# Late attention added to stored feed-forward units by accumulating transfers

### What is the reference?

```python
xn = layernorm(x)                                   # x: 2 x 4096 x 4096, f32
q = einsum('bse,edh->bsdh', xn, Wq) + bq            # 32 heads of 128
k = einsum('bse,edh->bsdh', xn, Wk) + bk            # 8 heads, repeated 4 times
v = einsum('bse,edh->bsdh', xn, Wv) + bv            # 8 heads, repeated 4 times
scores = einsum('bsdh,bseh->bsde', q, k) / sqrt(128)
att = einsum('bsde,bseh->bsdh', softmax(scores), v) # reshaped to 4096 columns
y = einsum('bsd,od->bso', xn, weight) + bias + lora # 4096 x 4096
out = x + att + y
```

### Which lines change?

The scratch tensor, the Z jobs and their order are gone. Every unit is stored straight to the output. For the 44 early units, GpSimd issues an accumulating transfer that adds the attention from on-chip memory to the unit's rows in the output, once the attention of that half is complete and the unit's store has landed. The 17 early units of half 0 are issued two at a time behind the weight loads from slice 20 on; the 27 of half 1 are issued behind the last weight load. The 20 late units are still summed on VectorE. The unit buffers are loaded three units ahead instead of two jobs ahead. The build of a query block on VectorE is done in step 4h + 8 instead of 4h + 6.

```diff
+ACC_FROM = 20
 def step_plan():
-    first = 2 * NPRE
-    jobs = [("U", u, False) for u in range(first)]
-    waiting = [[u for u in range(first) if u % 2 == half] for half in range(2)]
+    at_step = []
     ready_from = [31 + LAG + 2, 63 + LAG + 2]
-    ...
+    late_from = [64, 65]
+    done = 2 * NPRE
+    for n in range(STEPS + 1):
+        upto = min(64, 2 * NPRE + (G0 + n * (G1 + G2) + G1) // 33) if n < STEPS else 64
+        at_step.append(list(range(done, upto)))
+        for u in range(done, upto):
+            if n >= ready_from[u % 2]:
+                late_from[u % 2] = min(late_from[u % 2], u)
+        done = upto
+    return at_step, late_from
...
# SyncE
-            def job_load(k): ...
-            def job_store(k): ...
+            def unit_turn(u):
+
+                if late[u]:
+                    sy.wait_ge(s_add, adds[u])
+                else:
+                    sy.wait_ge(s_fev, u + 1)
+                sy.dma_start(out=out_d[u], in_=jb[u % NBUF][:]).then_inc(s_js[u % NBUF], 16)
+                w = u + NBUF - 1
+                if NBUF <= w < 64:
+                    sy.wait_ge(s_js[w % NBUF], 16 * (w // NBUF))
+                    sy.dma_start(out=jb[w % NBUF][:], in_=xr_d[w]).then_inc(s_jl[w % NBUF], 16)
...
-                sy.wait_ge(s_js[i], 16 * len(range(i, len(jobs), NBUF)))
+                sy.wait_ge(s_js[i], 16 * (64 // NBUF))
+            sy.wait_ge(s_acc, 16 * late.count(False))
# GpSimd
+            def add_attention(u):
+
+                if u is not None:
+                    j, half = u // 8, u % 2
+                    g.wait_ge(s_att, 32 * (half + 1))
+                    g.wait_ge(s_js[u % NBUF], 16 * (u // NBUF + 1))
+                    g.dma_start(out=out_d[u], in_=att[:, j * TPC + half * 512:j * TPC + (half + 1) * 512],
+                                accum_op=ALU.add).then_inc(s_acc, 16)
+
+            early = [[u for u in range(half, 64, 2) if not late[u]] for half in range(2)]
             for h in range(NH):
                 if h < 3:
                     g.wait_ge(s_v, 2 * (5 + h))
                 else:
                     g.wait_ge(s_fu, 2 * (h - 2))
                 g.dma_start(out=ring[h % 3][:], in_=wall[16 + h]).then_inc(s_w[h % 3], 16)
+                if h >= ACC_FROM:
+                    for _ in range(2):
+                        add_attention(early[0].pop(0) if early[0] else None)
+            for u in early[0] + early[1]:
+                add_attention(u)
# VectorE
-            def late_sum(k): ...
...
-                if n % 4 == 2 and 0 <= (n - 6) // 4 < 16 and n >= 6:
-                    q_block((n - 6) // 4)
+                if n % 4 == 0 and n >= 8 and (n - 8) // 4 < 16:
+                    q_block((n - 8) // 4)
```

More of the change, by code:

```diff
@@ L88, in build @@
     scr_b = nc.dram_tensor("scr_b", [8, P], F32, kind="Internal").ap()
-    scr_y = nc.dram_tensor("scr_y", [64, P, 512], F32, kind="Internal").ap()
     top = {"at": (nc.sbuf_base + 31) // 32 * 32}
@@ L178, in build @@
         s_js = [sem(f"js{i}") for i in range(NBUF)]
+        s_acc = sem("acc")
         s_bst = sem("bst")
@@ L212, in build @@
         s_S, s_ST, s_AV, s_mt = sem("S"), sem("ST"), sem("AV"), sem("mt")
[L214 to L218, removed]
+        at_step, late_from = step_plan()
+        late = [u >= late_from[u % 2] for u in range(64)]
+        adds = [sum(late[:u + 1]) for u in range(64)]
         block = ctx.enter_context(nc.Block())
@@ L240, in _ @@
                 sy.dma_start(out=stage[q % 4][:], in_=wq_d[q]).then_inc(s_sg[q % 4], 16)
[L242 to L255, removed]
+            def unit_turn(u):
+                if late[u]:
+                    sy.wait_ge(s_add, adds[u])
                 else:
                     sy.wait_ge(s_fev, u + 1)
-                    sy.dma_start(out=scr_y[u], in_=jb[k % NBUF][:]).then_inc(s_js[k % NBUF], 16)
+                sy.dma_start(out=out_d[u], in_=jb[u % NBUF][:]).then_inc(s_js[u % NBUF], 16)
[3 more added lines that the diff above has]
+                    sy.dma_start(out=jb[w % NBUF][:], in_=xr_d[w]).then_inc(s_jl[w % NBUF], 16)
             def s_side(hh):
@@ L282, in st_side @@
                              in_=scr_k[rows].rearrange("(i a) j d -> (a j) i d", i=4)).then_inc(s_k2[hh % 2], 16)
[L284 to L292, removed]
+            for u in range(2 * NPRE):
+                unit_turn(u)
             s_side(0)
@@ L300, in _ @@
                     st_side((n - LAG + 4) // 4)
[L301 to L306, removed]
+                for u in mine:
+                    unit_turn(u)
             for i in range(NBUF):
-                sy.wait_ge(s_js[i], 16 * len(range(i, len(jobs), NBUF)))
+                sy.wait_ge(s_js[i], 16 * (64 // NBUF))
+            sy.wait_ge(s_acc, 16 * late.count(False))
         @block.gpsimd
@@ L707, in xa_evac, with unit @@
                                     ALU.mult).then_inc(s_xaev, 1)
-            def unit(k):
-                u, late = jobs[k][1:]
+            def unit(u):
                 h, half = u // 2, u % 2
                 v.wait_ge(s_fu, u + 1)
-                v.wait_ge(s_jl[k % NBUF], 16 * (k // NBUF + 1))
-                v.scalar_tensor_tensor(jb[k % NBUF][:], bank(6 + half), fb[:, h:h + 1], jb[k % NBUF][:],
+                v.wait_ge(s_jl[u % NBUF], 16 * (u // NBUF + 1))
+                v.scalar_tensor_tensor(jb[u % NBUF][:], bank(6 + half), fb[:, h:h + 1], jb[u % NBUF][:],
                                        ALU.add, ALU.add).then_inc(s_fev, 1)
-                if late:
+                if late[u]:
                     v.wait_ge(s_fev, u + 1)
@@ L719, in unit @@
                     j = h // 4
-                    v.tensor_tensor(jb[k % NBUF][:], jb[k % NBUF][:],
+                    v.tensor_tensor(jb[u % NBUF][:], jb[u % NBUF][:],
                                     att[:, j * TPC + half * 512:j * TPC + (half + 1) * 512],
                                     ALU.add).then_inc(s_add, 1)
[L724 to L737, removed]
             q_weights(0, 10)
@@ L788, in _ @@
             k_block(0)
-            k = 2 * NPRE
             for n, mine in enumerate(at_step):
@@ L801, in _ @@
                         m_block(2 * tile)
-                for _ in mine:
-                    job(k)
-                    k += 1
+                for u in mine:
+                    unit(u)
                 if n % 8 == 2 and 1 <= n // 8 <= 8:
                     m_block(2 * (n // 8) - 1)
-                if n % 4 == 2 and 0 <= (n - 6) // 4 < 16 and n >= 6:
-                    q_block((n - 6) // 4)
+                if n % 4 == 0 and n >= 8 and (n - 8) // 4 < 16:
+                    q_block((n - 8) // 4)
                 if n % 4 == 1 and n // 4 + 1 < 16:
@@ L819, in _ @@
                                     ALU.mult).then_inc(s_att, 1)
-            for _ in tail:
-                job(k)
-                k += 1
     return nc
```

### Where does the old version spend its time?

One profiled execution on the slowest core, in us unless ns is written; L12 is line 12 of the kernel. 1 busy time (PEld: TensorE's weight loads), 2 busy tenths in 40 slices (PEclk: granted clock), 3 DMA queues, 4 the chain that ended last, 5 costly groups with the idle time before them and its releaser, 6 DMA issues.

```text
span 1109.2 us, 15074 instructions; the slowest of 8 cores (1098.6 to 1109.2 us)
## 1 busy us (share of the span) xinstructions
PE 941.8 (85%) x5768; PEld 416.6 (38%) x5768; DVE 534.0 (48%) x731; ACT 213.0 (19%) x137; POOL 27.8 (3%) x56
## 2 busy tenths in 40 slices
PE   1317989799996993899999999999998889997586
PEld 1104544344442441344444444444433334443232
DVE  2036542353355433502567767676776686322233
ACT  2015630013100330000002232232222223230000
POOL 2000010000000000000000000000000000000000
PEclk9658999999998997899999999999999999999889
DMA  9989679979999799802566465464777684647766
GB/s 244 223 142 129 200 203 205 266 248 258 269 317 336 220 262 302 287 26 67 122 154 147 121 127 145 104 154 110 158 203 187 160 209 111 143 99 197 206 201 208
DMA packets 89638, 207.13 MB, mean 187 GB/s; under 512 B 41824, under 2 KB 45920, under 8 KB 73952
## 3 DMA queue, kind: packets, MB, share of 16 engines
q1 hardware_dynamic: 74688, 146.82, 41.7%
q0 software_dynamic: 7360, 51.94, 27.4%
q10 hardware_dynamic: 7520, 7.41, 3.0%
HBM read 225.57 MB, written 32.51 MB: 233 GB/s over the span
## 4 chain that ended last, share of the span: by engine, by line
PE 44%; DMA 30%; DVE 12%; issue 8%; another core or an unknown queue 5%; ACT 1%; SPq 1%; DVEq 0%; ACTq 0%
PE pb L428 26%; DMA stage<-wq 18%; DMA jb<-xr 5%; DMA jb<-scr_y 4%; PE pb L371 3%; PE sc L371 3%; PE pb L362 3%; PE pb L525 2%; DVE bst L643 2%; DVE mbuf L796 2%; PE sc L510 2%; DVE jb L714 2%; PE sc L488 2%; DVE w L692 1%
## 5 line engine op out<-in xcount | busy, mean ns | idle before, releaser
L428 PE MATMUL pb<-xnT,w 128*128 128x512 bf16 x2048 | 482.1, 386 | 47.6 <-DVE jb L714 47.6
L428 PEld LDWEIGHTS pb<-xnT,w 128*128 128x128 bf16 x2048 | 192.1, 99 | 284.1 <-issue 80.9
L610 ACT ACTIVATE ex<-sc 128x2048 bf16<-128x2048 f32 x64 | 120.1, 1877 | 461.8 <-PE sc L514 457.6
L796 DVE TENSOR_REDUCE mbuf<-sc 128x16 bf16<-128x2048 f32 x64 | 146.3, 2286 | 88.0 <-PE sc L488 88.0
L678 DVE TENSOR_TENSOR stage<-stage 128x1024 f32<-128x1024 f32 x64 | 78.0, 1223 | 149.1 <-DMA stage<-wq 149.1
L371 PE MATMUL sc<-w,xnT 128*128 128x512 bf16 x384 | 85.8, 379 | 1.7 <-DVE w L692 1.7
L371 PE MATMUL pb<-w,xnT 128*128 128x512 bf16 x384 | 85.5, 379 | 0.0
L362 PE MATMUL pb<-w,xnT 128*128 128x512 bf16 x256 | 64.8, 415 | 22.2 <-DMA w<-wall 22.2
L714 DVE SCALAR_TENSOR_TENSOR jb<-pb,fb_sb,jb 128x512 f32<-128x512 f32 x64 | 47.8, 747 | 51.3 <-DMA jb<-xr 31.0
L352 PE MATMUL sc<-ident_sb,xn 128*128 128x128 bf16 x256 | 21.5, 260 | 52.3 <-ACT xn L565 47.1
L411 PE MATMUL sc<-xnT,w 128*128 128x512 bf16 x256 | 57.4, 386 | 8.9 <-DVE qkev L636 8.9
(11 more groups left out here) (56 smaller groups left out, 475.4 us busy)
## 6 DMA issues: line engine op xcount, KB each, us to landing
stage<-wq SPq DMA_DIRECT2D x64, 1024.0 KB, 9.8
w<-wall POOLq DMA_DIRECT2D x48, 1024.0 KB, 9.8
out<-jb SPq DMA_DIRECT2D x64, 256.0 KB, 2.6
jb<-xr SPq DMA_DIRECT2D x60, 256.0 KB, 4.5
xt<-x_in SPq DMA_DIRECT2D x7, 2048.0 KB, 25.6
scr_y<-jb SPq DMA_DIRECT2D x44, 256.0 KB, 5.8
jb<-scr_y SPq DMA_DIRECT2D x44, 256.0 KB, 4.0
scr_k<-qkev ACTq DMA_DIRECT2D x16, 128.0 KB, 9.8
```

The lines of the kernel that those rows point to most:

```text
L428: t.matmul(bank(6 + half), ring[h % 3][:, i * P:(i + 1) * P], xnT[:, i * TPC + half * 512:i * TPC + (half + 1) * 512], start=(i == 0), sto ...
L610: a.activation(ex[b % 2][:], sc[:], AF.Exp, scale=QSCALE).then_inc(s_exp, 1)
L796: v.reduce_max(mbuf[tile % 2][:].rearrange("p (g i u) -> p i g u", g=4, i=8)[:, n % 8], sc[:].rearrange("p (g u e) -> p g u e", g=4, u=4), ...
```

### How long did it take before?

| what | us |
|---|---|
| median of 3 runs (1115.4 to 1189.76) | 1117.34 |
| the profiled execution's own time | 1110.74 |
| its span on the slowest core (core 1) | 1109.2 |
| spans of the 8 cores | 1098.6 to 1109.2 |
| TensorE busy | 941.8 (85%) |
| VectorE busy | 534.0 (48%) |
| ScalarE busy | 213.0 (19%) |

### What was predicted before the run?

The accumulating queue was taken to set the end: from near 1008 us, 43 + 9 + 6 = 58 us, span near 1068 us, about 41 us less than 1109. From 1117 that gives 1076 us, range 1056 to 1112.

### What happened to the run time?

The kernel now needs 2.9% less time.

The changed kernel takes 1079.33 us (median of 4 runs, 1077.12 to 1081.53). Against the kernel before on the same chip the ratio is 0.9712, with a 95% interval of 0.9677 to 0.9748: 2.9% faster, about 32 us. The ratio is taken from executions in which no die's cores were slowed, which leaves out the kernel before's longest, 1189.76 us. The profiled execution spans 1080.0 us on its slowest core, core 2 (before 1109.2 us, core 1).

The account below looks back on a forecast made before the run.

Parts of the forecast that it names:

- VectorE's transfer waits bounded the tail before: Tail: VectorE waits 50.9 us for stored units to come back and 19.1 us for the residual input.
- The steps lose TensorE's 12.6 us wait for the maximum: Steps: 17 sums leave VectorE and most of the 12.6 us goes with them; steps end near 984 us.
- The block build's move counts nothing: Steps: moving the query block build shifts work on VectorE within them; nothing counted for it.
- The accumulating queue, behind the last weight load, sets the end: Tail: 27 odd accumulations start near 1008 us and end the span near 1068 us; TensorE ends near 1051 us.
- The size of that term: Tail queue: 43 us for 27 accumulations, 9 us for plain transfers, 6 us for the weight load; 58 us together.
- What follows the last transfer: End of the kernel: about 2 us taken after the last transfer, span ending near 1068 us.
- The start of the tail: Kernel before: TensorE leaves the last attention step at about 996 us; the tail then takes 113 us.
- The nearness of the time: Whole kernel: span near 1068 us, about 41 us less than 1109; from 1117 that gives 1076 us.
- The way to the other side: Tail: each accumulation takes 4.5 us or more, 27 after 1008 end at 1132, time near 1140 us; chance slower 0.15.

### Why was the prediction right?

The kernel became 2.9% faster (1079 us, forecast 1076 us), and mostly by the way that was named; that the time came within 3 us is in part luck (below). The main cause: before, VectorE worked off units, reloads and late sums in one fixed order and waited for their transfers, in the steps 15.2 us on the slowest core (11.9 us for the residual input and 3.3 us for reloads) and in the tail 70 us. The change takes the reloads away, and TensorE then sets the pace of both: its wait in the steps for the maximum of the scores, which VectorE takes, falls from 12 to 16 us to 1.4 us, and it runs through to its last unit. Of the 32.2 us won, 14.5 us come from the steps and 17.6 us from the tail. TensorE's own pace would give 51.8 us: with the last 27 accumulating transfers left out, a core ends 527.6 us after its first scoring, before 579.4 us. Those transfers take 19.6 us of it back, 15.4 us because they land late and 4.2 us because GpSimd's closing instruction ends only 4 us behind the last of them.

- **VectorE's transfer waits bounded the tail before.** Right. In the changed kernel VectorE waits for TensorE there (51.1 us) and, as far as the trace shows, for no transfer, and TensorE runs at 0.216 us a matmul to its last unit. Loading three jobs ahead in the kernel before, without anything else, won 10.9 us of the 32.2 us: depth is a part of the cause, but the landings grew longer with it (store 2.5 to 4.3 us) and the wait for reloads stayed at about 50 us. The changed kernel with loads two ahead was not run, so what the depth is worth there stays open.
- **The steps lose TensorE's 12.6 us wait for the maximum.** Right; the wait fell to 1.3 us and the steps by 14.5 us. The prediction gave the credit to 17 sums that leave VectorE, and that is a part of it at most. The kernel before with loads three ahead, sums and all, wins 5.7 us of the 14.5 us, while VectorE's transfer waits in the steps all but go on seven cores (2 to 6 us left): waits for the residual input, which the prediction left out here. If the parts add up, the moved block build accounts for about 2.2 us of the remaining 8.8 us (next point) and the reloads and sums together for 6.6 us. How these two share it was not separated; the 17 sums at 0.69 us each are 12 us of VectorE's time.
- **The block build's move counts nothing.** Right within the resolution. With it put back the ratio to before was 0.9707 against 0.9712; the steps took 2.2 us more, with TensorE's wait for the maximum up from 1.4 to about 4.2 us.
- **The accumulating queue, behind the last weight load, sets the end.** Right, the point that mattered most. Without those 27 transfers, and equally with plain writes in their place, every core ends about 19.6 us earlier.
- **The size of that term** was too small. It was put together as 43 us for 27 accumulations at twice a plain transfer, 9 us of plain transfers beside them and 6 us for a weight load, 58 us in all. From the first issue to the last landing it was 62.8 us on the slowest core. The parts, as shares of all 16 engines' time, come to an estimated 47.5 us (1.76 us each), 12.4 us and 6.3 us, 66 us, a little more than the clock shows because packets of two queues overlap. An accumulation costs 2.2 to 2.3 plain writes of the same shape (0.73 to 0.79 us), near the two that were assumed; the rest is the traffic beside it.
- **What follows the last transfer** was taken at about 2 us. It was 4.2 us: GpSimd's closing instruction ends 4.0 us behind the last landing from its queue. The prediction has no term for it.
- **The start of the tail was read a step too early.** The prediction put the end of the steps before at 996 us, where the chain of waits turns from TensorE to VectorE. The last normalization started only at 999.4 us, and TensorE weighted the last block at 998.4 us. So the tail before was 110 us from the last normalization, not 113 us, and less of it could be won. In the changed kernel the queue was issued from 1013 us on, not 1008 us; about 2 of these 5 us come from the slowest core's later first scoring (531.2 us, before 529.3 us), the rest from this reading.
- **The nearness of the time** is luck in part. Start, size and close of the queue were forecast 5, 5 and 2 us too small, which add up, and the span is 12 us off: 1068 us forecast, 1080.0 us on the slowest core. The time is only 3 us off, because 8 us had been allowed between span and time, of which the changed kernel's profiled execution shows 1.5 us (1081.53 us against 1080.0 us). The gain was forecast at 41 us and measured at 32 us.
- **The way to the other side**, 4.5 us for each accumulation, did not come about: 2.3 us each on the clock. Its sums, and the one for 3.3 us, count the 27 accumulations alone, without the 15 us of other traffic that the forecast counts beside them.
- **What the place in the queue costs.** Issued 8, 8 and 11 at a time behind the last three weight loads, the same transfers let the cores end 9.3 us earlier (ratio to before 0.9614), but the last two weight loads then land after 24.5 and 38.1 us instead of about 10 us on the slowest core, and TensorE stalls for 4.1 to 10.5 us. So of the 19.6 us about half was due to the late start, and the rest came back mostly as that stall.

### What carries over to other kernels?

An accumulating transfer is a good exchange for a reload, a sum and a second store where an in-order engine waits for those: it takes the wait off the engine and leaves only a queue. But the queue has a price (here 2.2 to 2.3 plain writes each) and a place: what can only start at the end must fit beside the compute that is left, with the 4 us in which GpSimd closes behind it, and what is put ahead of loads in the same queue delays the loads. Where a trace ends in transfers after the last compute instruction, measure the floor by leaving them out, and compare stretches from a common event on each core rather than spans.

### What did the runs show of the hardware?

- The accumulation from on-chip memory into main memory kept all 16 engines busy for an estimated 1.7 to 1.8 us per 256 KB of f32 with 2 KB rows, against 0.73 to 0.79 us for a plain write of the same shape from the same queue. The accumulations went in 2 KB packets, the plain writes in 4 KB packets.
- GpSimd's closing DRAIN ended 3.96 us after the last transfer from its queue had landed: at 1079.75 us after 1075.79 us with the accumulations at the end, at 1059.93 us after 1055.97 us with plain writes in their place (there hidden behind the last units), and at 1064.17 us after 1060.21 us with the accumulations issued earlier.
- Issuing an accumulation takes GpSimd longer than issuing a plain write: 27 in a row took 23.76 us (0.88 us each), the 27 plain writes 15.3 us (0.57 us each). Single records overlap, so their durations say little (tile view of the output, changed kernel, duration ns min/median/max); the issue was done at 1037 us, 39 us before the last transfer landed, so it was not the limit:

```profile
L303 POOL DMA_DIRECT2D out<-att x44: 877/2314/7018, 815.6 to 1029.8; - x44
```

- What is issued behind accumulations in one queue lands late: a weight load of 1 MB landed in about 10 us with a free queue, in 11.3 us when the 27 accumulations were issued right behind it, and in 24.5 and 38.1 us when 8 and 16 had been issued ahead of it. Loads of 256 KB on the other queue landed in 10.9 us beside those (4.4 us with the 27 left out).
